# Leaving padded keys out of attention's sums with a factor per partition on VectorE instead of a mask matmul

**Profiler page.** One profiled execution on the slowest core, in us unless ns is written; L12 is line 12 of the kernel. 1 busy time (PEld: TensorE's weight loads), 2 busy tenths in 40 slices (PEclk: granted clock), 3 DMA queues, 4 the chain that ended last, 5 costly groups with the idle time before them and its releaser, 6 DMA issues.

```text
span 2936.3 us, 42283 instructions; the slowest of 8 cores (2925.6 to 2936.3 us)
## 1 busy us (share of the span) xinstructions
PE 2758.7 (94%) x13448; PEld 1195.2 (41%) x13716; DVE 1325.8 (45%) x2218; ACT 1296.9 (44%) x1330; POOL 126.0 (4%) x244
## 2 busy tenths in 40 slices
PE   3999999998898999999999999999999998999999
PEld 3444444443343433333343434334444454544444
DVE  6221111214877777776767676661221133312111
ACT  6101010103788988888888989990000021100000
POOL 0000000000000000000000001001001000011000
PEclk9999999999999999999999999999999999999999
DMA  9977777756130303030312101509877869478832
GB/s 264 143 115 111 108 113 117 112 85 106 25 58 1 58 1 58 1 58 1 58 19 40 30 1 26 91 1 177 176 160 140 162 175 217 134 144 183 175 97 72
DMA packets 77028, 280.07 MB, mean 95 GB/s; under 512 B 8720, under 2 KB 9104, under 8 KB 62864
## 3 DMA queue, kind: packets, MB, share of 16 engines
q0 software_dynamic: 33616, 176.24, 37.8%
q1 hardware_dynamic: 38592, 84.33, 10.1%
q10 hardware_dynamic: 4608, 16.78, 2.0%
HBM read 417.89 MB, written 33.55 MB: 154 GB/s over the span
## 4 chain that ended last, share of the span: by engine, by line
PE 68%; ACT 11%; DVE 8%; DMA 6%; issue 5%; ACTq 0%; DVEq 0%; SPq 0%; another core or an unknown queue 0%
PE big L585 25%; PE big L421 15%; ACT uring L681 10%; PE big L500 9%; PE bank L514 7%; DMA xres<-xown 4%; PE big L397 2%; PE bank L399 2%; PE bank L360 2%; DVE tsum L859 2%; DVE tsum L863 2%; PE bank L469 1%; PE bank L479 1%; DMA qr<-xown 1%; DVE kwork L785 1%
## 5 line engine op out<-in xcount | busy, mean ns | idle before, releaser
L681 ACT ACTIVATE uring<-big,shift 128x1024 bf16<-128x1024 f32 (+1 forms) x1056 | 1114.3, 1099 | 153.7 <-PE big L500 114.4
L500 PE MATMUL big<-qr,KV 128*128 128x512 bf16 x2037 | 623.3, 380 | 42.0 <-ACT uring L681 31.4
L585 PE MATMUL big<-xnT,qr 128*128 128x512 bf16 x2754 | 613.6, 380 | 6.7 <-DVE xsum L1010 3.3
L514 PE MATMUL bank<-uring,KV 128*128 128x512 bf16 x2030 | 611.3, 379 | 7.9 <-DVE qr L906 5.2
L421 PE MATMUL big<-xnT,wq 128*128 128x512 bf16 x1988 | 450.2, 381 | 14.6 <-DVE xnT L778 6.5
L585 PEld LDWEIGHTS big<-xnT,qr 128*128 128x128 bf16 x2816 | 275.0, 98 | 333.0 <-issue 6.6
L1010 DVE TENSOR_TENSOR xsum<-big,xres 128x512 f32<-128x512 f32 x128 | 88.5, 692 | 545.0 <-DMA xres<-xown 230.3
L859 DVE TENSOR_TENSOR tsum<-uring 128x1024 bf16<-128x1024 bf16 x341 | 234.9, 689 | 217.6 <-ACT uring L681 215.2
L500 PEld LDWEIGHTS big<-qr,KV 128*128 128x128 bf16 x2080 | 172.2, 97 | 387.3 <-issue 291.2
L514 PEld LDWEIGHTS bank<-uring,KV 128*128 128x128 bf16 x2080 | 202.1, 97 | 255.6 <-issue 12.6
L421 PEld LDWEIGHTS big<-xnT,wq 128*128 128x128 bf16 x2048 | 197.4, 98 | 256.8 <-issue 30.9
(11 more groups left out here) (122 smaller groups left out, 1644.8 us busy)
## 6 DMA issues: line engine op xcount, KB each, us to landing
wq<-wqh POOLq DMA_DIRECT2D x32, 1024.0 KB, 10.0
xnT<-xt POOLq DMA_DIRECT2D x32, 1024.0 KB, 9.5
xnT<-woh POOLq DMA_DIRECT2D x48, 512.0 KB, 24.4
xnT<-wbh POOLq DMA_DIRECT2D x40, 512.0 KB, 26.1
qr<-xown SPq DMA_DIRECT2D x8, 2048.0 KB, 21.7
qr<-xt POOLq DMA_DIRECT2D x16, 1024.0 KB, 11.7
xe<-xt POOLq DMA_DIRECT2D x16, 1024.0 KB, 11.7
xres<-xown SPq DMA_DIRECT2D x64, 256.0 KB, 10.3
```

The source lines that it names most:

```text
L500: ins = t.matmul(to, key_tile(j), qr[:, 4096 + e * 512:4096 + (e + 1) * 512], start=True, stop=not masks)
L514: ins = t.matmul(ppv[e % 2], value_tile(j), u_t(b, 1, i), start=(j == 0), stop=(j == e))
L585: ins = t.matmul(yps[n % NB], raw3[:, tt, c * 128:(c + 1) * 128], ws[s % 3][:, c * 512:(c + 1) * 512], start=(c == 0), stop=(c == 31 and s ...
L681: s.activation(u_t(b, len(tiles)), big[b % 2][:, 0:n], AF.Exp, bias=shift[:], scale=SCALE).then_inc(a_exp, 1)
```

**Timings so far.**

- median of 3 executions: 2939.33 us (2934.13 to 3294.15)
- profiled execution, its own time: 2937.9 us
- its span, slowest core (core 2): 2936.3 us
- spans of the 8 cores: 2925.6 to 2936.3 us
- PE busy: 2758.7 us, 94%
- DVE busy: 1325.8 us, 45%
- ACT busy: 1296.9 us, 44%
- attention stage (first to last scores matmul): 692.2 to 1976.5 us
- exponentials, L681: 1056, 1114.3 us busy, 1099 ns each
- mask matmuls, L503: 128 (64 for the pad, 64 for the diagonal)

**Reference program.**

```python
q = (x @ wq).reshape(B, T, 32, 128)
k = x @ wk
v = x @ wv
scores = einsum('bqhd,bkd->bhqk', q, k) / sqrt(128)
scores = where(causal, scores, -inf)
probs = softmax(scores)
out = einsum('bhqk,bkd->bqhd', probs, v).reshape(B, T, C) @ wo
```

**Change tried.** The pad mask's matmuls are gone; the diagonal's stay. In the first group of each query tile, the addition that takes in key tile 0 multiplies it with a factor per partition (0 for a padded key, 1 otherwise) in one scalar_tensor_tensor of 128x512; where that addition covered 128x1024, the other half is an addition of its own. The constant that is loaded is 128x1 float32 instead of 128x512 bf16.

```diff
@@ -135,7 +135,7 @@
     bflat = nc.dram_tensor("bflat", [128, D], F32, kind="ExternalInput").ap()
     ident_in = nc.dram_tensor("identc", [128, 128], BF16, kind="ExternalInput").ap()
     diag_in = nc.dram_tensor("diagc", [128, 512], BF16, kind="ExternalInput").ap()
-    pad_in = nc.dram_tensor("padc", [128, 512], BF16, kind="ExternalInput").ap()
+    pad_in = nc.dram_tensor("padc", [128, 1], F32, kind="ExternalInput").ap()
     sel_in = nc.dram_tensor("selc", [128, 256], F32, kind="ExternalInput").ap()
     out_d = nc.dram_tensor("out", [1024, D], F32, kind="ExternalOutput").ap()
     x2scr = nc.dram_tensor("x2scr", [1024, D], F32).ap()
@@ -152,7 +152,8 @@
         ident = left(held, "identsb", [128, 128], BF16)
 
         masks = left(held, "masks", [128, 1024], BF16)
-        diagneg, padneg = masks[:, 0:512], masks[:, 512:1024]
+        diagneg = masks[:, 0:512]
+        nopad = left(held, "nopad", [128, 1], F32)
         ones = left(held, "ones", [128, 128], BF16)
         eps_t = left(held, "epst", [128, 1], F32)
         shift = left(held, "shift", [128, 1], F32)
@@ -496,11 +497,10 @@
                         t.wait_ge(a_vt, e // 4 + 1)
                     for i, j in enumerate(tiles):
                         to = big[b % 2][:, i * 512:(i + 1) * 512]
-                        masks = [m for m, on in ((padneg, j == 0), (diagneg, j == e)) if on]
                         ins = t.matmul(to, key_tile(j), qr[:, 4096 + e * 512:4096 + (e + 1) * 512],
-                                       start=True, stop=not masks)
-                        for m in masks:
-                            ins = t.matmul(to, ident[:], m[:], start=False, stop=m is masks[-1])
+                                       start=True, stop=(j != e))
+                        if j == e:
+                            ins = t.matmul(to, ident[:], diagneg[:], start=False, stop=True)
                     ins.then_inc(p_sc, 1)
 
                 def weighted(b):
@@ -851,11 +851,23 @@
                     if i - NRED in SUM_ENDING:
                         v.wait_ge(p_den, SUM_ENDING[i - NRED] + 1)
                     to = red[i % NRED]
+
+                    first = b0 == FIRST_BATCH[e]
+                    if pairs == 0 and first:
+                        v.tensor_scalar(to[:], u_t(b0, 1), nopad[:], None, OP.mult).then_inc(d_red, 1)
+                    elif pairs == 0:
+                        v.tensor_copy(to[:], u_t(b0, 1)).then_inc(d_red, 1)
                     if pairs == 0:
-                        v.tensor_copy(to[:], u_t(b0, 1)).then_inc(d_red, 1)
                         add_to_sum(i)
                         return
-                    if pairs >= 2:
+                    if pairs >= 2 and first:
+                        v.scalar_tensor_tensor(tsum[:, 0:512], u_t(b0, 1), nopad[:], u_t(b0 + 1, 1),
+                                               OP.mult, OP.add).then_inc(d_t, 1)
+                        v.tensor_tensor(tsum[:, 512:1024], u_t(b0, 1, 1), u_t(b0 + 1, 1, 1),
+                                        OP.add).then_inc(d_t, 1)
+                        n += 2
+                        v.wait_ge(d_t, n)
+                    elif pairs >= 2:
                         v.tensor_tensor(tsum[:], u_t(b0, 2), u_t(b0 + 1, 2), OP.add).then_inc(d_t, 1)
                         n += 1
                         v.wait_ge(d_t, n)
@@ -864,10 +876,15 @@
                         n += 1
                         v.wait_ge(d_t, n)
                     x = tsum[:] if pairs >= 2 else u_t(b0, 2)
+                    if pairs == 1 and first:
+                        ins = v.scalar_tensor_tensor(to[:], x[:, 0:512], nopad[:], x[:, 512:1024],
+                                                     OP.mult, OP.add)
+                    else:
+                        ins = v.tensor_tensor(to[:], x[:, 0:512], x[:, 512:1024], OP.add)
                     if len(last) == 2:
-                        v.tensor_tensor(to[:], x[:, 0:512], x[:, 512:1024], OP.add).then_inc(d_red, 1)
+                        ins.then_inc(d_red, 1)
                     else:
-                        v.tensor_tensor(to[:], x[:, 0:512], x[:, 512:1024], OP.add).then_inc(d_t, 1)
+                        ins.then_inc(d_t, 1)
                         n += 1
                         v.wait_ge(d_t, n)
                         v.tensor_tensor(to[:], to[:], u_t(b1 - 1, 1), OP.add).then_inc(d_red, 1)
@@ -1100,7 +1117,7 @@
             def sp(s):
                 s.dma_start(ident[:], ident_in).then_inc(c_setup, 16)
                 s.dma_start(diagneg[:], diag_in).then_inc(c_setup, 16)
-                s.dma_start(padneg[:], pad_in).then_inc(c_setup, 16)
+                s.dma_start(nopad[:], pad_in).then_inc(c_setup, 16)
                 s.dma_start(sel[:], sel_in).then_inc(c_setup, 16)
                 for tt in range(8):
                     if tt >= 4:
@@ -1204,11 +1221,11 @@
                 xp[p] = xu[u]
         xt = np.ascontiguousarray(
             xp.reshape(NGROUP, 512, NCHUNK, 128).transpose(0, 3, 2, 1).reshape(NGROUP, 128, NCHUNK * 512))
-        pad = np.where((key >= 16 * i) & (key < 112), MASKED, 0.0) + 0.0 * col
+        nopad = np.where((key >= 16 * i) & (key < 112), 0.0, 1.0).astype(np.float32)
         in_maps.append({
             "xown": np.ascontiguousarray(xu[i::8].reshape(1024, D)), "xt": xt, "wqh": wqh, "wkvh": wkvh,
             "woh": woh, "wbh": wbh, "bbase": bbase, "wra": wra, "bflat": bflat, "identc": ident,
-            "diagc": diag, "padc": np.ascontiguousarray(pad.astype(bf)), "selc": sel,
+            "diagc": diag, "padc": np.ascontiguousarray(nopad), "selc": sel,
         })
 
     res = run_bass_kernel_spmd(nc, in_maps, core_ids=list(range(8)))
```

**Outcome.** The kernel needs nearly the same time, 0.23% more.

The changed kernel takes 2946.65 us (median), the kernel before 2942.36 us over the same sessions. The ratio of the two is 1.0023, 95% interval 1.0012 to 1.0034: **slower by 6.8 us** (3.5 to 10.0 us of 2942). Faster by 8 us was forecast, in a range of 2920 to 2942 us. The medians include executions in which one die ran at a lower clock; the ratio leaves them out.

A forecast was written before the change was run, and what follows sets the result against it. PE and ACT were taken to set the pace of the attention stage in turns, with slack on DVE. 2939.3 - 9.7 (pad matmuls removed) + 1.5 (longer DVE additions) = 2931 us, range 2920 to 2942.

The forecast's parts named there:

- the second term: Attention stage, first groups of 61 query tiles: longer VectorE additions, nearly all absorbed by idle time, charged 1.5 us.
- The gain on TensorE: Attention stage: one pad matmul fewer per query tile, 64 x 0.215 = 13.8 us less work, 9.7 us of it gained.
- The 70%: Share of the 13.8 us on the path, as projections fill roughly 80 of every 112 batches and PE sets the pace.
- VectorE's work: First group of 61 query tiles: split addition with multiply adds at most 0.487 us a tile, 29.7 us in all.
- What of it lies on the path: Attention stage: DVE's idle share of some 28% takes nearly all of the added 29.7 us; 1.5 us charged.
- The slack of eight and of three to five batches: Attention: exponentials need the sums only eight batches later, the denominator's matmul three to five batches later.
- The rival that was named: Attention: ACT sets the pace nearly everywhere, the 13.8 us buy nothing, delayed buffer release costs all 29.7 us: 2969 us.

**Why the prediction was wrong.**

The prediction gave the kernel 9.7 us for the removed matmuls, charged 1.5 us for the longer additions, and came to 8 us faster. It is 6.8 us slower, and the main cause is the second term: the added VectorE work cost about 15 us of the kernel's time, not 1.5.

- **The gain on TensorE: right in size.** 64 matmuls of 0.215 us, of which 70% were taken to lie on the path, made 9.7 us. With the masks left out and nothing added on VectorE, the kernel ran 7.9 us faster (4.1 to 11.5), and the attention stage was 8.9 us shorter. The 70% was read from no row, and that it came out so well is in part luck: nothing was gained in the short query tiles 4 to 13, where VectorE sets the pace, and 9.0 of 10.8 us in tiles 14 to 63, in the mean of the 8 cores.
- **VectorE's work: right in recorded durations, too large in time.** At most 0.487 us a tile and 29.7 us in all were forecast, taken from the float32 row of the same operation; the durations give 0.478 us and 29.2 us. The scalar_tensor_tensor does not profit from bf16 inputs here (749 against 751 ns), where the plain addition of the same shape takes 417 ns. But its recorded duration reaches 0.08 us into the next operation. By the starts a tile took 0.39 us more, and VectorE was busy for 23 us more. The Trainium skill ("VectorE: DVE Perf Modes", The perf-mode tier table) gives two-tensor additions a 2x mode for bf16 in SBUF; the 417 ns against 686 ns for float32 agree with it in direction.
- **What of it lies on the path: the step that failed.** The prediction said that "DVE's idle share of some 28% takes nearly all of it", and charged 1.5 us. From the kernel with the masks merely left out (0.9973 of the time before) to the full change (1.0023) it is 14.7 us of kernel time and 18.0 us of attention: nearly 80% of the 23 us. With the factor added and the masks kept the kernel ran 19.7 us slower than before, attention 20.2 us longer. With the wide addition split but the factor replaced by a plain addition, VectorE had some 4 us more to do than with the masks left out, and attention was 6.2 us longer. The idle 28% was no reserve. VectorE takes its operations in their order, and at the turn of a query tile they come in bursts with hardly a gap: additions, two transposes, a reciprocal, the normalisation, then the squares for which TensorE waits. The idle time lies between the bursts, as the waits for exponentials (215 us of VectorE's idle time before), and cannot take up work inside one.
- **The slack of eight and of three to five batches.** The prediction asked when the exponentials' buffers and the denominators need the sums, and found them not needed for that long. For the denominators this did not hold everywhere: on core 2 TensorE already waited 13.9 us for those sums before the change, 9.7 us of it in the short tiles up to 860 us, and 19.8 us after it. And it left out that the squares of the key projection stand behind the additions on the same engine. TensorE waited 22.5 us for them before and 27.7 us after; in one late tile 1.76 us with the masks left out and 2.15 us in the changed kernel. The waits of the kernel before were in its profile, and so was a stretch of short tiles (740 to 790 us) in which VectorE was busy for 43.7 of 50 us.
- **The rival that was named** (no gain from TensorE, and all 29.7 us on the path because the exponentials' buffers come free later, 2969 us) had the direction right and both sizes too large. The gain did not vanish, and 18.0 us arrived. ScalarE's waits for VectorE's sums did grow, but only from 9.7 us with the masks left out to 12.8 us in the changed kernel (core 2).
- **The clock, not in the prediction at all.** With the factor on VectorE the granted clock of TensorE falls more often. In the mean of the 8 cores, the lost clock (half of the time at the lower level, 1.2 GHz) was 6.4 us in attention before, 6.2 us with the masks left out, 15.6 us in the changed kernel and 16.4 us with the factor and the masks kept. So the falls come with VectorE's work and not with the missing matmuls. They are part of the 18.0 us and not beside it. On six cores with complete records the stage grew by 17.8 us from masks left out to full change: TensorE was idle for 9.8 us more, and the same 5512 matmuls took 8.0 us more. No run kept the clock up with the factor in place, so what the kernel would take without the falls stays open.

**What to carry to other kernels.**

An engine's idle share over a stage says nothing on whether it can take more work: look at where in its order the work goes in, and at what stands behind it that another engine waits for. Here the added operation stood in a burst, and of 23 us of added VectorE work 18 us reached the end of the stage. A longer wait of TensorE can cost twice, once as waiting and once as matmuls at the lower clock: here 9.8 and 8.0 us. A multiply folded into a bf16 addition is not free on VectorE: measured, 749 ns instead of 417 ns, and splitting the wide addition took another 0.07 us from start to start. Take such costs from the distance of the starts, for recorded durations can overlap.

**What the runs showed of the hardware.**

- scalar_tensor_tensor of 128x512 takes 749 ns with bf16 inputs and 751 ns with float32; tensor_tensor of that shape takes 417 to 425 ns in bf16 and 686 ns in float32.
- Waits of TensorE for VectorE of much the same length were followed by matmuls 0.43 us apart instead of 0.215 us in some cases and not in others: 2.62 us (changed kernel), 2.23 us (masks left out) and 1.77 us (kernel before) were, 2.23 us at the same place in the kernel before was not, all on core 2. Half of the time at the lower level in attention was 6.4 us a core in the kernel before and 15.6 us in the changed kernel, where the longest wait for a square had grown from 2.2 to 2.6 us.
